# Expert steps with the rows stationary and 256 columns of weights moving, h turned on TensorE, and step registers loaded for eight pairs at a time

## The diff under test

In a pair the operands of gate and up change places. Before, 128 columns of weights are stationary and the 128 rows of the step move, so h comes out with the expert's inner dimension on the partitions. After, the rows are stationary and the 256 columns of gate and up together move, half as many matmuls for the same columns; h comes out with the rows on the partitions, and TensorE turns it (two float32 transposes a pair) before its high and low parts are made. The shared expert keeps its order. The results' transposes move to banks 2 and 3. TensorE loads the registers of eight pairs at once instead of four, experts as multiples of 128 that are multiplied by 6 when used; ScalarE loads for eight pairs too, with one load call for each. On ScalarE the high part of h moves ahead of silu, one slot later.

```diff
-        w_row = sb("w_row", [1, STEPS], I32)
-        r_row = sb("r_row", [1, STEPS], I32)
+        step_row = sb("step_row", [1, PAIRS, 4], I32)
...
-        GU, DN, XT, YT = (4, 5), (6, 7), (2, 3), (0, 1)
+        GU, DN, XT, YT, HT = (4, 5), (6, 7), (2, 3), (2, 3), (0, 1)
...
-            def gate_up_mm(u, experts, rows):
-
-                if u >= 2:
-                    pe.wait_ge(clipped, u - 1)
-                n = 2 * cols_of(u) // len(experts)
-                for half in range(2):
-                    for i, expert in enumerate(experts):
-                        dst = bank[GU[u % 2]][:, (half * len(experts) + i) * n:(half * len(experts) + i + 1) * n]
-                        mm = three(dst, [weights_of(expert, 2 * c + half) for c in range(DC)], rows[i])
-                mm.then_inc(gu_done, 1)
+            def gate_up_mm(u, experts, firsts):
+
+                pe.wait_ge(clipped, u - 1)
+                for i, (expert, r) in enumerate(zip(experts, firsts)):
+                    mm = three(bank[GU[u % 2]][:, i * 2 * P:(i + 1) * 2 * P],
+                               [[xd[:, part * DC + c, bass.ds(r, W)] for part in range(2)] for c in range(DC)],
+                               [weights_of(expert, c * 2 * P, 2 * P) for c in range(DC)])
+                mm.then_inc(gu_done, 1)
+
+            def turn_h(u):
+                pe.wait_ge(hh_ready, u + 1)
+                if u >= SHARED + 2:
+                    pe.wait_ge(ht_ready, u - 1)
+                for i in range(2):
+                    mm = pe.transpose(bank[HT[u % 2]][:, i * P:(i + 1) * P], hh[:, u % 2, i * P:(i + 1) * P], ident)
+                mm.then_inc(hturned, 1)
...
-            BLOCK = 4
+            BLOCK = 8
             def step_values(pair):
-                n = min(2 * BLOCK, STEPS - 2 * pair)
-                steps = slice(2 * pair, 2 * pair + n)
-                _, ws = nc.values_load_multi_w_load_instructions(
-                    w_row[0:1, steps], engines=[mybir.EngineType.PE], min_val=0, max_val=(E - 1) * WE,
-                    skip_runtime_bounds_check_because="the experts' numbers were bounded where they were counted")
-                _, rs_ = nc.values_load_multi_w_load_instructions(
-                    r_row[0:1, steps], engines=[mybir.EngineType.PE], min_val=0, max_val=ROWS,
-                    skip_runtime_bounds_check_because="the rows were bounded where they were counted")
-                for i in range(n // 2):
-                    rows_of[pair + i] = (ws[2 * i:2 * i + 2], rs_[2 * i:2 * i + 2])
+                _, values = nc.values_load_multi_w_load_instructions(
+                    step_row[0:1, pair:pair + BLOCK, :].rearrange("p n v -> p (n v)"), engines=[mybir.EngineType.PE],
+                    min_val=0, max_val=ROWS,
+                    skip_runtime_bounds_check_because="experts and rows were bounded where they were counted")
+                for i in range(BLOCK):
+                    v = values[4 * i:4 * i + 4]
+                    rows_of[pair + i] = ([e * (WE // P) for e in v[0:2]], v[2:4])
...
                 for b in turned_in(s):
                     turn_rows(b)
+                if SHARED <= s - 1 < UNITS:
+                    turn_h(s - 1)
                 if 0 <= s - 2 < UNITS:
                     down_mm(s - 2, rows_of[s - 2 - SHARED][0] if s - 2 >= SHARED else None)
...
             def low_h_of(u):
                 dve.wait_ge(hth_ready, u + 1)
-                n = 2 * cols_of(u)
-                dve.tensor_tensor(hTs[:, u % 3, 1, 0:n], hh[:, u % 2, 0:n], hTs[:, u % 3, 0, 0:n],
-                                  ALU.subtract).then_inc(ht_ready, 1)
+                dve.tensor_tensor(hTs[:, u % 3, 1, :], hh[:, u % 2, :] if u < SHARED else bank[HT[u % 2]][:, 0:2 * P],
+                                  hTs[:, u % 3, 0, :], ALU.subtract).then_inc(ht_ready, 1)
...
             def high_h_of(u):
                 if u >= 3:
                     act.wait_ge(dn_done, u - 2)
-                act.wait_ge(hh_ready, u + 1)
-                n = 2 * cols_of(u)
-                act.activation(hTs[:, u % 3, 0, 0:n], hh[:, u % 2, 0:n], ACT.Copy).then_inc(hth_ready, 1)
+                if u < SHARED:
+                    act.wait_ge(hh_ready, u + 1)
+                    source = hh[:, u % 2, :]
+                else:
+                    act.wait_ge(hturned, u - SHARED + 1)
+                    source = bank[HT[u % 2]][:, 0:2 * P]
+                act.activation(hTs[:, u % 3, 0, :], source, ACT.Copy).then_inc(hth_ready, 1)
...
             rows_of = {}
-            BLOCK = 4
+            BLOCK = 8
             def step_values(pair):
-                n = min(2 * BLOCK, STEPS - 2 * pair)
-                _, rows = nc.values_load_multi_w_load_instructions(
-                    r_row[0:1, 2 * pair:2 * pair + n], engines=[mybir.EngineType.Activation], min_val=0, max_val=ROWS,
-                    skip_runtime_bounds_check_because="the rows were bounded where they were counted")
-                for i in range(n // 2):
-                    rows_of[pair + i] = rows[2 * i:2 * i + 2]
+                for p_ in range(pair, pair + BLOCK):
+                    _, rows_of[p_] = nc.values_load_multi_w_load_instructions(
+                        step_row[0:1, p_, 2:4], engines=[mybir.EngineType.Activation], min_val=0, max_val=ROWS,
+                        skip_runtime_bounds_check_because="the rows were bounded where they were counted")
...
+                if 1 <= s <= UNITS:
+                    high_h_of(s - 1)
                 if s < UNITS:
                     silu(s)
...
-                if s < UNITS:
-                    high_h_of(s)
```

More of the change, by code:

```diff
@@ L27 @@
 TWOS = TILES // 2
-W = 128
-STEPS = 64
+W = P
+STEPS = 2 * ceil((ROWS + E * (W - 1)) // W / 2)
 PAIRS = STEPS // 2
@@ L33 @@
 UNITS = SHARED + PAIRS
-DIV_UP, DIV_SHIFT = 1, 7
+DIV_SHIFT = 7
 FAR = 1.0e30
@@ L277, in attn_moe_program @@
         ht_ready = sem("ht_ready")
+        hturned = sem("hturned")
         dn_done = sem("dn_done")
@@ L341, in turned_back_in, with halves_of @@
             return range(twos_final(pair - 1), twos_final(pair)) if 0 <= pair < PAIRS else range(0)
-        def cols_of(unit):
-            return P if unit < SHARED else W
-        GU, DN, XT, YT = (4, 5), (6, 7), (2, 3), (0, 1)
+        GU, DN, XT, YT, HT = (4, 5), (6, 7), (2, 3), (2, 3), (0, 1)
         LAST_SLOT = UNITS + 4
+        def halves_of(u):
+            if u < SHARED:
+                return [gu[:, u % 2, half * 2 * P:(half + 1) * 2 * P].rearrange("p (i n) -> p i n", i=2) for half in range(2)]
+            steps = gu[:, u % 2, :].rearrange("p (i h n) -> p i h n", i=2, h=2)
+            return [steps[:, :, half, :] for half in range(2)]
         def turn(t):
@@ L570, in turn_back, with weights_of, shared_gate_up_mm @@
                 mm.then_inc(yt_done, 1)
[L572 to L576, removed]
-            def gate_up_mm(u, experts, rows):
+            def weights_of(expert, at, n):
+                cols = slice(expert * WE + at, expert * WE + at + n) if isinstance(expert, int) else bass.ds(expert + at, n)
+                return [w[:, cols] for w in (w_hi, w_lo)]
+            def shared_gate_up_mm(u):
+                pe.wait_ge(xsl_ready, u + 1)
                 if u >= 2:
                     pe.wait_ge(clipped, u - 1)
-                n = 2 * cols_of(u) // len(experts)
+                toks = slice(u * 2 * P, (u + 1) * 2 * P)
+                rows = [[xs[:, part * DC + c, toks] for part in range(2)] for c in range(DC)]
                 for half in range(2):
-                    for i, expert in enumerate(experts):
-                        dst = bank[GU[u % 2]][:, (half * len(experts) + i) * n:(half * len(experts) + i + 1) * n]
-                        mm = three(dst, [weights_of(expert, 2 * c + half) for c in range(DC)], rows[i])
+                    mm = three(bank[GU[u % 2]][:, half * 2 * P:(half + 1) * 2 * P],
+                               [weights_of(E, (2 * c + half) * P, P) for c in range(DC)], rows)
                 mm.then_inc(gu_done, 1)
+            def gate_up_mm(u, experts, firsts):
[12 more added lines that the diff above has]
+                mm.then_inc(hturned, 1)
             def down_mm(u, experts):
@@ L595, in down_mm @@
                         mm = three(bank[DN[u % 2]][:, i * D:(i + 1) * D], [[hTs[:, u % 3, part, i * P:(i + 1) * P] for part in range(2)]],
-                                   [[w[:, E * WE + 4 * P:E * WE + 6 * P] for w in (w_hi, w_lo)]])
+                                   [weights_of(E, 4 * P, 2 * P)])
                 else:
@@ L604, in down_mm @@
                             at = (i * DC + c) * W
-                            mm = three(bank[DN[u % 2]][:, at:at + W], [weights_of(expert, 4 + c)],
+                            mm = three(bank[DN[u % 2]][:, at:at + W], [weights_of(expert, (4 + c) * P, P)],
                                        [[hTs[:, u % 3, part, i * W:(i + 1) * W] for part in range(2)]])
@@ L690, in _ @@
```

(33 more changed lines are left out.)

## What the kernel has to compute

```python
def _clamped_swiglu(x, wg, wu, wd):
    g = jnp.clip(x @ wg.T, -ALPHA, ALPHA)
    u = jnp.clip(x @ wu.T, -ALPHA, ALPHA)
    return jax.nn.silu(g) * u @ wd.T
...
logits = flat @ router_w.T                      # 1024 tokens, D = 256
scores = jnp.sqrt(jax.nn.softplus(logits))
_, idx = jax.lax.top_k(scores + expert_bias, K) # K = 4 of E = 32
...
def body(acc, xs):
    wg, wu, wd, p = xs                          # I = 128
    return (acc + p[:, None] * _clamped_swiglu(flat, wg, wu, wd), None)
out, _ = jax.lax.scan(body, jnp.zeros_like(flat), (gate_w, up_w, down_w, probs.T))
out = out + _clamped_swiglu(flat, shared_gate_w, shared_up_w, shared_down_w)
```

## Baseline

| what | before |
|---|---|
| time, median of 3 runs | 319.23 us (319.23 to 321.88) |
| the profiled execution's own time | 321.97 us |
| its span | 320.2 us |
| PE busy | 224.7 us (70%), 1808 matmuls |
| PE weight loads | 167.9 us (52%) |
| DVE, ACT, POOL busy | 186.7 us (58%), 138.5 us (43%), 67.4 us (21%) |
| PE share of the chain that ended last | 48%, of it line 447 34% |
| mean granted clock | 0.823 |

### Profiler output for the unedited kernel

How to read it: one execution, slowest core, us unless ns; L and a number is a source line. 1 busy time by engine, 2 the same in 40 slices (tenths; PEclk the granted TensorE clock), 3 DMA queues, 4 the chain that set the end, 5 groups by cost and what they waited for, 6 DMA issues and landing times.

```text
span 320.2 us, 6035 instructions
## 1 busy us (share of the span) xinstructions
PE 224.7 (70%) x1808; PEld 167.9 (52%) x1808; DVE 186.7 (58%) x484; ACT 138.5 (43%) x333; POOL 67.4 (21%) x71
## 2 busy tenths in 40 slices
PE   0699919999826355998998989798989989610000
PEld 0354406789624343766767767575868777500000
DVE  3887784988878887565344434333444424204885
ACT  2788564667654042323354434333332423520233
POOL 0000030000000016444344400000354435660000
PEclk9999965999965557799997989989797979955555
DMA  7845655355660003112221210000021212228811
GB/s 225 341 139 164 187 168 158 98 169 152 181 208 17 0 2 98 48 57 65 66 68 35 68 33 3 2 2 0 25 79 51 79 39 75 94 98 289 268 49 49
DMA packets 16875, 31.60 MB, mean 99 GB/s; under 512 B 2512, under 2 KB 9808, under 8 KB 16848
## 3 DMA queue, kind: packets, MB, share of 16 engines
q1 hardware_dynamic: 13776, 22.84, 22.7%
q0 software_dynamic: 3072, 8.39, 8.2%
HBM read 24.93 MB, written 6.29 MB: 98 GB/s over the span
## 4 chain that ended last, share of the span: by engine, by line
PE 48%; DVE 25%; DMA 12%; issue 6%; ACT 5%; POOL 2%; SPq 1%; POOLq 0%; DVEq 0%; ACTq 0%
PE bank L447 34%; DMA front<-in_experts 6%; DVE rings L1016 4%; DVE w_lo L733 4%; PE bank L517 3%; DVE middle L1118 3%; PE bank L503 3%; DVE front L1009 3%; POOL choice_rows L424 2%; PE bank L568 2%; PE bank L482 2%; DMA out<-rings 2%; DMA middle<-in_expand 2%; ACT rings L1391 1%; ACT w_hi L1173 1%
## 5 line engine op out<-in xcount | busy, mean ns | idle before, releaser
L447 PE MATMUL bank<-front,w_hi 128*128 x512 | 77.5, 234 | 13.0 <-issue 9.6
L1016 DVE TENSOR_SCALAR rings<-bank 128x512 f32<-128x512 f32 x36 | 24.9, 692 | 80.1 <-PE bank L447 80.1
L447 PEld LDWEIGHTS bank<-front,w_hi 128*128 x512 | 40.8, 100 | 34.5 <-issue 17.7
L447 PE MATMUL bank<-front,w_lo 128*128 x256 | 57.9, 228 | 0.0
L1331 ACT ACTIVATE rings<-rings 128x256 f32<-128x256 f32 x36 | 15.0, 417 | 88.7 <-DVE rings L1016 88.7
L424 POOL DMA_INDIRECT choice_rows<-cst,home x32 | 31.2, 976 | 70.6 <-DVE cst L1044 57.7
L417 POOL DMA_INDIRECT logit_work<-x_rows,token x32 | 30.8, 963 | 55.8 <-PE bank L558 29.7
L733 DVE SCALAR_TENSOR_TENSOR w_lo<-front,w_hi 128x768 f16<-128x768 f32 x33 | 33.3, 1020 | 7.7 <-ACT w_hi L1173 7.5
L1173 ACT ACTIVATE w_hi<-front 128x768 f16<-128x768 f32 x33 | 27.6, 838 | 10.9 <-DMA front<-in_experts 10.9
L447 PE MATMUL bank<-rings,w_hi 128*128 128x128 f16 x256 | 29.6, 234 | 0.1
L447 PE MATMUL bank<-rings,w_lo 128*128 128x128 f16 x128 | 26.7, 231 | 0.0
(11 more groups left out here) (172 smaller groups left out, 380.1 us busy)
## 6 DMA issues: line engine op xcount, KB each, us to landing
front<-in_experts SPq DMA_DIRECT2D x33, 384.0 KB, 3.3
w_hi<-choice_rows SPq DMA_DIRECT2D x8, 512.0 KB, 8.4
front<-in_x SPq DMA_DIRECT2D x2, 512.0 KB, 5.0
x_rows<-z_sb SPq DMA_DIRECT2D x8, 128.0 KB, 3.4
out<-rings SPq DMA_DIRECT2D x8, 128.0 KB, 1.7
cst<-in_consts SPq DMA_DIRECT2D x1, 740.5 KB, 8.5
middle<-in_expand SPq DMA_DIRECT2D x1, 576.0 KB, 5.7
middle<-in_expand SPq DMA_DIRECT2D x1, 512.0 KB, 7.1
```

What stands on the lines that cost most here:

```text
L447: mm = pe.matmul(dst, lefts[c][a_], rights[c][b_], start=(c == 0 and a_ + b_ == 0), stop=(c == n - 1 and a_ == 1))
L1016: dve.tensor_scalar(gu[:, u % 2, 0:n], bank[GU[u % 2]][:, 0:n], ALPHA * UP, -ALPHA * UP, ALU.min, ALU.max).then_inc(clipped, 1)
```

## A guess before measuring

It took TensorE's queue, computing addresses and issuing, to pace the 32 pairs. Gains of 11, 13 and 0 to 4 us, less about 1 and 2 us, made about 22 us: 298 us likeliest, between 287 and 312 us.

## On the chip

The edit saved 5.3% of the run time.

The kernel takes 302.73 us (median of 4 runs, 302.40 to 304.08), against 319.70 us before (median of 4 runs, 319.23 to 321.88). The ratio is 0.9465, with a 95% interval of 0.9411 to 0.9518, so it is 4.8 to 5.9% faster. The profiled execution took 302.78 us, and its span is 300.7 us, 19.5 us less than before.

What follows compares the result with a forecast made beforehand.

Steps and rivals of the forecast that it cites:

- That the queue binds, not the columns: Gate and up of a pair: TensorE's address work and issue set the pace, so they fall from 2.71 to 1.63 us.
- The gathering slots: Some sixteen slots while rows are gathered: from 4.1 us to TensorE's own sum, 3.2 to 3.5 us, saving 11 us in all.
- The later slots: The other sixteen slots, the plain sum of TensorE's instructions: each saves 1.08 less 0.27 us, 13 us in all.
- The 1 us more for the last pair: At the last pair, turning h was to add about 1 us.
- TensorE's register loads: Each register load of 1.21 us halves in number and may double in length, worth 0 to 4 us.
- ScalarE's eight loads: ScalarE's eight separate register loads may stall some slots, costing 2 us.
- The way to a loss: Gate and up column-bound at the low clock (2.74 us), plus register multiplying: 325 us; chance 0.08 of over 1% slower.

## Afterwards

### Why the prediction was right, and where its sum was off

**The main cause of the outcome.** The kernel went from 319.7 to 302.73 us since TensorE's queue, which works out run-time addresses in registers ahead of the matmuls that use them, has fewer of these register operations: 20 a pair instead of 28. They had set the pace. With the operands swapped and the register loads left as before, the kernel took 292.3 us, 28 us less; the new register loads gave 11 us of that back. With the old order and all its matmuls kept, but the weights of gate and up at fixed addresses (16 operations a pair), the kernel took 286.6 us. With the new order, the old loads and the old number of matmuls put back (36 a pair, 20 operations) it took 297.3 us, and with half the columns of gate and up taken out of the new order it stayed where it was, 292.5 against 292.3 us. So the operations count, the columns don't, and the number of matmuls counts for some 5 us.

The size of one operation can be read between gathering and scattering, where TensorE waits for no other engine. The mean of three slots there:

| what | matmuls a pair | register operations a pair | one slot, us |
|---|---|---|---|
| before | 36 | 28 | 3.82 |
| before, gate and up at fixed addresses | 36 | 16 | 2.55 |
| operands swapped, old loads | 24, and 2 transposes | 20 | 2.96 |
| the same, half the columns of gate and up | 24, and 2 transposes | 20 | 2.96 |
| the same, gate moved twice by 24 matmuls | 36, and 2 transposes | 20 | 2.97 |

Twelve operations fewer at the same matmuls are 1.27 us, some 0.1 us each. (The first of the three slots before ran at a granted clock of 0.58; without it the mean is 3.69 us, and the price 0.1 us as well.) Divided by all its operations the slot before is 0.14 us each, and down alone had 8 in 1.05 us, 0.13 us each. Twelve matmuls of 128 columns, most of whose operations the queue had done ahead during the transposes in front of them, took 0.67 us, 0.056 us each. Where the queue sets the pace, a register operation thus costs nearly twice as much as a matmul of 128 columns. The Trainium skill, "TensorE: Matmul & The Clock Gate", section "Wait — 56ns, not 53.3ns?", gives 55.6 ns from start to start for back-to-back matmuls of this size at the full clock; by the 0.67 us, the trace agrees.

**That the queue binds, not the columns.** The prediction said that fresh addresses pace gate and up, 1.63 us for the twelve matmuls with the most of them. The mechanism was right, and gate and up mostly took 1.70 to 1.89 us after, at the full clock. It counted addresses (sixteen and eight for twelve matmuls) where the queue has operations (twelve and eight); the time it read from the trace wasn't touched by that.

**The gathering slots.** It forecast that the cycle of gate and up, clip and low part of the rows gives way to TensorE's own sum of 3.2 to 3.5 us, from 4.1. Measured: 3.2 to 3.3 us, and in most of these slots the chain after runs through TensorE alone.

**The later slots.** It took such a slot as 2.71 us for gate and up and 1.05 us for down, and forecast 1.08 us less for gate and up and 0.27 us more for turning h. The two transposes took 0.22 us, and a scattering slot went from about 4.0 us (2.7 for gate and up, 0.5 for the four transposes, 0.7 for down, and waits) to 3.05 us. Both parts together were forecast at 24 us of gain; with the old loads kept, the swap was worth 28 us. The 1 us more for the last pair doesn't show: from the end of its gate and up to the end of the span it was 48.3 us before and 47.7 us after.

**TensorE's register loads.** It said that half as many, each up to twice as long, would bring 0 to 4 us. One load of 32 values took 2.23 us, four times, and two of 8 had taken 0.59 us each, eight times, so the sum is 8.9 us against 9.5 us. Nothing of that shows in the time: with the operands swapped and one load of sixteen values on ScalarE the kernel took 290.6 us with TensorE loading for eight pairs, and with the old loads, for four pairs, 292.3 us; their intervals overlap.

**ScalarE's eight loads: the term that was mis-sized.** The prediction gave them 2 us. They cost 11 to 12 us: with one load of sixteen values in their place the kernel took 290.56 us instead of 302.73. Each load of two values takes 0.49 us, nearly as much as one of eight (0.55 us), eight in a row take 3.9 us, and each row stalled ScalarE's high parts, and TensorE behind them. That happened four times: the slots with a row took 5.2, 6.1, 4.7 and 6.5 us instead of 3.0 to 3.3. Behind two of the rows TensorE's clock was low for a while as well (granted 0.50 and 0.60 in the stretches behind them), which is 1.0 and 1.4 us of it. The idle time that ScalarE had before, some 2 us a slot, looked like room for the loads, and the same loads in the old order made the kernel just 3 us slower: two of the rows cost 2 us each while rows were gathered, and the two in scattering slots cost nothing. With the operands swapped those two cost time too. The slots had become shorter, ScalarE waited 1.7 us in one for the transposes of h (53.1 us in 32 waits) where it had waited 2.4 us for the clip (68.2 us in 28), and its high part of h now waits for TensorE to turn h. Which of these made the scattering slots pay, no run separates.

**The sum.** Its terms, 24 us, 0 to 4 us, less 1 and 2 us, add up to 21 to 25 us of gain, where it said about 22; the measured gain is 17 us. Two misses work against each other: the swap gave 4 us more than forecast, and ScalarE's loads took 9 to 10 us more. That 302.73 lies only 5 us from the 298 forecast is in part owed to that.

**The way to a loss.** The prediction's strongest way to the other side was a kernel whose matmuls of 256 columns are bound by columns at the low clock, with added register work for multiplying the expert by 6. The multiplication put no operation into the queue: a pair of the change has 20, as many as with the operands swapped and the old loads, where nothing is multiplied. The low clock did show, in three slots behind a wait of TensorE, twice for its own load of registers and once behind ScalarE's row: gate and up took 2.34, 2.74 and 2.74 us there at a granted clock of 0.65, 0.50 and 0.50, against 1.75, so 0.6 to 1 us each. Behind another wait of 2.13 us gate and up took 1.85 us at the full clock. It didn't hold in most slots: the mean granted clock from 136 to 195 us was 0.97.

### What to carry to other kernels

Count the operations on run-time addresses between matmuls before counting matmuls: where twelve matmuls take 1.05 us with eight such operations among them and 0.67 us when most of these are done ahead, fewer fresh addresses are worth more than fewer or shorter matmuls. On ScalarE a load of two register values took 0.49 us, and one of sixteen 1.11 us, so put the values side by side in memory and take them in one load. And slack that a cost is to hide in has to be read from the slot as it will be after the change, not as it was before: the same loads cost 3 us in the old slots and 11 us in the new ones.

### What the runs showed of the hardware that was not expected

The operations on registers show as busy for 46 and 32 ns (median), in the view of one line of the kernel before, us 201 to 222:

```profile
L447 PEldq FUSED_REGOPS  x80: 46/46/79, 201.1 to 221.2; - x80
...
L447 PEldq ALU_OP  x60: 32/32/32, 201.3 to 221.3; - x60
```

The view covers five pairs. Sixteen and twelve of them a pair make 1.1 us busy, but a slot there is 3.8 us, and with twelve of the operations taken away it fell by some 0.1 us for each; what fills the rest, no row tells, and it stays open.

A register load took 0.49 us for 2 values, 0.55 for 8 and 1.11 for 16 on ScalarE, 0.59 for 8 and 2.23 for 32 on TensorE, so from 8 values on each further one costs about 0.07 us (1.64 us for 24, 0.56 for 8). TensorE's load of eight values before:

```profile
L674 PEldq TENSOR_LOAD <-w_row x8: 589/598/775, 132.2 to 255.6; - x8
```

The Trainium skill, "DMA: Bandwidth & Descriptors", section "Latency and other measured facts", gives about 600 ns as the floor of a `tensor_load`. The load of 8 values on TensorE agrees; that of 2 values on ScalarE is below it, and there the measurement decides.
